# Channels in pairs: a convolution's cross-patch part on half of TensorE's rows, and its hidden tensor stored in wider packets

## The chip, the cores and the metric

The kernel runs on all 8 cores of one Trainium2 chip, one image of the batch per core, with no exchange between them. The metric is the device time of the slowest core in microseconds (us). A core has TensorE (matmuls, and the loads of their weights beside them), VectorE, ScalarE, GpSimd, and SyncE, which issues all DMAs of this kernel in one queue.

## The reference

For each image x (64 channels, 256 x 256, fp32):

```python
x = conv1x1(x, w_in) + b_in                   # 64 -> 256 channels
xp = patches of 8 x 8
x = irfft2(rfft2(xp) * fft_filter)            # a circular convolution inside each patch
x = depthwise_conv7x7(x, w_dw) + b_dw         # 256 channels, reaches into the patches around
x = gelu(x)
x = conv1x1(x, w_out) + b_out                 # 256 -> 64
```

## The kernel before

The filter in a patch and the 7 x 7 taps are both linear, so they are merged into one "composite" per channel: it maps the 64 pixels of a patch onto the 14 x 14 pixels that the taps reach. fp32 values are split in two parts, `hi` (rounded to TensorE's fp32r) and `lo` (the rest), and a product is taken as hi·hi + lo·hi + hi·lo.

**First stage** (`conv_in_beside_composites`). 16 strips of 16 pixel rows. Each is loaded, split, multiplied by w_in and copied from PSUM to `h_first` or `h_last`; `store` writes a strip's h to DRAM in 8 DMAs (lines 183 to 188), 15 strips of 16 (the last stays in `h_last`). Between these sets of matmuls the units of the composites are worked off.

**Middle stage** (`composites_applied_then_conv_out`, until `g` is stored). A loop over 256 channels, in 64 groups of `GRP` = 4. A frame of h is a block of 16 x 8 pixels: 128 pixels on 128 partitions, 16 x 32 blocks of it along the columns. A channel's output has 128 pixels on the partitions and 17 x 34 blocks. Per channel:

- VectorE adds the bias and rounds (`hi`, line 768), takes the rest (`lo`, line 776), copies half of both to partitions 0 to 63 (`beside` line 777, `low` line 781). Twice per group it makes the low part of the next group's composites (`elo`, line 736).
- ScalarE casts the other half of `low` and `beside` (line 651), twice per group the composites (`ehi`, line 659), and takes the gelu of the finished channel (line 682).
- TensorE (line 616) makes 18 matmuls: 12 for the part `over` (two x-halves of the composite, three products, two PSUM banks) and 6 for the part `under`, which is what the composite's last six rows reach: 48 output pixels, one block further down.
- GpSimd copies the last strip of h and makes the low part of the composites' last rows.
- SyncE goes through the groups in one order: load h of group k+2 (`load_h`, line 513; two buffers), load the composites of group k+4 (`load_e`, line 501; three DMAs into three buffers), then `store_g(k)`: four small DMAs as each gelu ends, and two large ones.

**Last stage.** 128 steps of w_out's product, bound to other lines and not edited.

## Time and profile before

| | |
|---|---|
| median of 3 runs | 1362.66 us (1361.86 to 1368.04) |
| profiled execution | 1363.37 us; span of its slowest core 1361.6 us |
| TensorE, VectorE, ScalarE, GpSimd busy | 90%, 79%, 73%, 8% of the span |
| DMA | 338.07 MB, 248 GB/s over the span |
| first stage | 0 to about 404 us |
| middle stage | matmuls from 424.2 us, last channel begun before 1093 us |

Times are those of the slowest core, core 7. Shares of busy time are averages over three stages with different limits; a matmul's busy time includes its way through the array, so that TensorE's 90% isn't 90% of its peak. A queue or a wait is read in its own stage.

### The profile page before, as it was taken

The numbers are of one execution on the slowest core, as the hardware profiler recorded it, in microseconds if no ns is written. First come the engines' busy times: TensorE is split into PE (matmuls) and PEld (weight loads), VectorE is DVE, ScalarE is ACT, GpSimd is POOL, SyncE is SP. The second block draws the span as 40 slices with busy tenths as digits, with TensorE's granted clock in tenths as the row PEclk, the third lists the DMA queues.
The fourth block names the chain that finished last, engine by engine and source line by source line (L and its number), as shares of the span: only waits on it lengthen the run. The fifth ranks groups of instructions, "written<-read, shape, count | busy, mean of one in ns | idle before, by whom it ended". The sixth has DMA issues, their size and how long they took to land.

```text
span 1361.6 us, 23444 instructions; the slowest of 8 cores (1343.5 to 1361.6 us)
## 1 busy us (share of the span) xinstructions
PE 1219.4 (90%) x8464; PEld 1089.8 (80%) x8464; DVE 1076.9 (79%) x1672; ACT 989.0 (73%) x1390; POOL 111.6 (8%) x197
## 2 busy tenths in 40 slices
PE   2999999999965999999989999989999978887776
PEld 2999999999965989898989999989999944433332
DVE  4657666676756989888989998988998969998887
ACT  2546555555635888878978887878888868887775
POOL 0000000000001111111112111111111100000000
PEclk9878887778876888788878887878887878998999
DMA  8499999899976988898989988889898679999994
GB/s 181 94 277 263 245 272 286 208 288 257 265 214 163 262 230 248 235 229 241 262 231 254 259 244 236 262 231 239 242 265 242 186 239 340 328 330 324 325 314 124
DMA packets 257240, 338.07 MB, mean 248 GB/s; under 512 B 14860, under 2 KB 199782, under 8 KB 250086
## 3 DMA queue, kind: packets, MB, share of 16 engines
q1 hardware_dynamic: 257126, 336.57, 88.6%
q8 instruction: 69, 1.13, 0.4%
q14 instruction: 45, 0.37, 0.1%
HBM read 174.77 MB, written 153.09 MB: 241 GB/s over the span
## 4 chain that ended last, share of the span: by engine, by line
DMA 29%; DVE 26%; PE 7%; issue 4%; ACT 3%; SPq 1%; ACTq 0%
DMA sp_h<-hidden 24%; DVE sp_lo L776 7%; DVE sp_hi L768 5%; DMA y<-h_last 5%; PE out_ps L616 4%; PE out_ps L631 3%; DVE sp_beside L777 3%; DVE sp_elo L736 3%; DVE h_last L795 3%; DVE out_graw L792 3%; DVE sp_low L781 3%; ACT out_ghi L699 2%; DMA sp_eraw<-composites 1%; DVE out_direct L792 1%; SPq L510 0%
## 5 line engine op out<-in xcount | busy, mean ns | idle before, releaser
L616 PE MATMUL out_ps<-sp_hi,sp_ehi 128*128 128x272 f32 (+1 forms) x1024 | 322.1, 315 | 48.9 <-DVE sp_low L781 48.9
L616 PE MATMUL out_ps<-sp_hi,sp_elo 128*128 128x272 f32 (+1 forms) x1024 | 316.9, 309 | 0.0
L616 PE MATMUL out_ps<-sp_lo,sp_ehi 128*128 128x272 f32 (+1 forms) x1024 | 316.6, 309 | 0.0
L616 PEld LDWEIGHTS out_ps<-sp_hi,sp_ehi 128*128 128x128 f32 x1024 | 224.7, 219 | 60.8 <-DVE sp_low L781 31.0
L651 ACT CAST sp_low<-sp_hi 64x512 fp32r<-64x512 f32 x256 | 164.5, 643 | 91.5 <-DVE sp_hi L768 85.8
L616 PE MATMUL out_ps<-sp_low,sp_ehi 128*48 128x238 f32 (+3 forms) x1024 | 227.6, 308 | 0.0
L616 PEld LDWEIGHTS out_ps<-sp_lo,sp_ehi 128*128 128x128 f32 x1024 | 227.1, 222 | 0.0
L616 PEld LDWEIGHTS out_ps<-sp_hi,sp_elo 128*128 128x128 f32 x1024 | 224.4, 219 | 0.0
L631 PE MATMUL out_ps<-out_ghi,out_w_parts 128*64 128x512 f32 x512 | 173.5, 422 | 50.6 <-DVE out_graw L792 41.6
L776 DVE SCALAR_TENSOR_TENSOR sp_lo<-sp_h,sp_b_in,sp_hi 128x512 fp32r<-128x512 f32 x256 | 192.2, 751 | 4.6
L682 ACT ACTIVATE sp_g<-out_ps,sp_b_dw 128x561 f32<-128x561 f32 x256 | 186.1, 727 | 8.9 <-PE out_ps L616 5.1
L768 DVE TENSOR_SCALAR sp_hi<-sp_h,sp_b_in 128x512 fp32r<-128x512 f32 x256 | 130.0, 508 | 68.0 <-DMA sp_h<-hidden 55.1
L238 PE MATMUL in_psx<-in_w_hi,in_xsplit 128*128 128x256 f32 x512 | 155.8, 330 | 22.5 <-DVE in_xsplit L354 15.5
L631 PEld LDWEIGHTS out_ps<-out_ghi,out_w_parts 128*64 128x64 f32 x512 | 65.2, 143 | 131.1 <-DVE out_graw L792 84.2
L651 ACT CAST sp_beside<-sp_hi 64x512 fp32r<-64x512 f32 x256 | 163.4, 638 | 0.0
L616 PE MATMUL out_ps<-sp_beside,sp_elo_under 128*48 128x238 f32 (+1 forms) x512 | 159.6, 312 | 0.0
L792 DVE TENSOR_TENSOR out_graw<-out_graw,out_ghi 128x1024 fp32r<-128x1024 f32 x112 | 136.3, 1227 | 23.6 <-ACT out_ghi L699 22.2
L239 PE MATMUL in_psx<-in_w_lo,in_xsplit 128*128 128x256 f32 x512 | 145.9, 310 | 0.0
L616 PEld LDWEIGHTS out_ps<-sp_low,sp_ehi 128*48 128x48 f32 x1024 | 139.0, 137 | 0.2
L238 PEld LDWEIGHTS in_psx<-in_w_hi,in_xsplit 128*128 128x128 f32 x512 | 115.5, 226 | 25.0 <-issue 17.9
L702 ACT ACTIVATE h_last<-out_ps,out_bias 64x512 f32<-64x512 f32 x64 | 82.3, 1286 | 51.4 <-PE out_ps L631 38.3
L239 PEld LDWEIGHTS in_psx<-in_w_lo,in_xsplit 128*128 128x128 f32 x512 | 116.1, 227 | 0.0
(68 smaller groups left out, 2037.3 us busy)
## 6 DMA issues: line engine op xcount, KB each, us to landing
sp_h<-hidden SPq DMA_DIRECT2D x64, 960.0 KB, 11.6
out_graw<-gelu SPq DMA_DIRECT2D x54, 1056.0 KB, 14.0
gelu<-sp_g SPq DMA_DIRECT2D x64, 726.0 KB
hidden<-in_h_first SPq DMA_DIRECT2D x64, 512.0 KB, 5.0
hidden<-h_last SPq DMA_DIRECT2D x56, 512.0 KB, 6.7
sp_eraw<-composites SPq DMA_DIRECT2D x128, 196.0 KB, 7.1
in_xs<-x SPq DMA_DIRECT2D x32, 512.0 KB, 8.5
y<-h_last SPq DMA_DIRECT2D x16, 1024.0 KB, 12.9
```

What stands on the lines that cost most here:

```text
L238: pe.matmul(out, lhs, real(whi[:, :]), start=True, stop=False)
L239: mm = pe.matmul(out, lhs, real(wlo[:, :]), start=False, stop=True)
L616: mm = pe.matmul(bank[0:reached, r0 + dy - t0:r1 + dy - t0, 0:cols], real(e.rearrange("p y x -> p (y x)")), real(v[:, c % V_SLOTS, r0:r1, ...
L631: mm = pe.matmul(y_ps[0:D, q % NB].rearrange("p (t c) -> p t c", c=BX), real(w_parts[:, f, a]), real(v[:, f]), start=i == 0, stop=i == len ...
L651: done = act.copy(real(t[64:128, c % V_SLOTS, :, PAD:PAD + BX]), src)
L682: act.activation(g[:, k % 2, j], ps[:, c % BUFS, AT:AT + TY * TROW].rearrange("p (t c) -> p t c", c=TROW)[:, :, 0:TX], ACT.Gelu, bias=b_dw ...
L702: act.activation(dst, src, ACT.Identity, bias=bias[:, 0:1]).then_inc(y_out[0], 1)
L736: dve.tensor_tensor(real(elo[:, k % E_SLOTS, :, dx, :, 0:cols]), comp, ehi[:, k % E_SLOTS, :, dx, 0:BLK_Y, 0:cols], ALU.subtract).then_inc ...
L768: dve.tensor_scalar(real(big), src, in_bias, None, ALU.add).then_inc(h_hi, 1)
L776: dve.scalar_tensor_tensor(real(rest), src, in_bias, big, ALU.add, ALU.subtract).then_inc(h_lo, 1)
L777: dve.tensor_copy(real(beside[0:64, slot, :, 2 * PAD:2 * PAD + BX]), hi[64:128, slot, :, inside]).then_inc(lower_dve, 1)
L792: dve.tensor_tensor(real(window(q)), window(q), ghi[:, q % HI_SLOTS], ALU.subtract).then_inc(g_lo, 1)
```

## The change

**Pairs by parity.** Channel c's frame no longer has copies on other partitions. The part that reaches across is taken for an even and an odd channel together: for the even one as before, below its frame (`under`: partitions 64 to 127 of h, 6 rows of pixels, 48 outputs), for the odd one, whose frame in the output begins eight pixel rows higher, above it (`above`: partitions 0 to 63, 128 outputs). An under and an above alternate, on different halves of the rows and always in different PSUM banks (`1 - b` against `b`, and the banks' border one block later for odd channels, so that both have the same columns). The tiles `low`, `beside`, `elo_under` and the instructions that fill them are gone. The composites are loaded once, to partitions 64 to 127, and cast and differenced in four parts per group. `hi` and `lo` have 4 slots (3 before), h has 3 buffers (2 before). `store_g` issues five large DMAs per group (2 before).

**h in DRAM.** It is laid out for eight channels (`HGRP`), so that a store writes runs of 1024 bytes (512 before). `load_h` takes four of the eight: 15 runs of 512 bytes per partition, where it took 7680 bytes in one.

**Order.** The first loads are h of group 0, composites 0, the biases, composites 1, h of group 1, composites 2. In the loop the composites of group k+3 are loaded (k+4 before).

```diff
-                sp.dma_start(h_view[u, :, c0 // GRP:c1 // GRP, :],
-                             hs[u % 2][:, c0:c1, :].rearrange("p (g j) b -> p g (j b)", j=GRP)
+                sp.dma_start(h_view[u, :, c0 // HGRP:c1 // HGRP, :],
+                             hs[u % 2][:, c0:c1, :].rearrange("p (g j) b -> p g (j b)", j=HGRP)
...
-    SPLIT_T = BY // 2
-    AT = BANK - SPLIT_T * TROW
+    SPLIT_T = (BY // 2, BY // 2 + 1)
+    AT = [BANK - split * TROW for split in SPLIT_T]
...
             def load_e(k):
...
-                for parts, r0, y0 in ((slice(0, 64), 0, 0), (slice(64, 128), PATCH, 0), (slice(0, 64), BLK_Y, PATCH)):
-                    rows = SPREAD - y0
-                    sp.dma_start(dst[parts, r0 * row:(r0 + rows) * row],
-                                 e_dram[k][:, y0 * row:]).then_inc(e_loaded[k % E_SLOTS], DMA)
+                wait(sp, e_lo, 4 * (k - E_SLOTS + 1))
+                sp.dma_start(eraw[64:128, k % E_SLOTS].rearrange("p r c x -> p (r c x)"), e_dram[k]
+                             ).then_inc(e_loaded[k % E_SLOTS], DMA)
 
             def load_h(k):
-
-                wait(sp, h_lo, GRP * (k - 1))
-                sp.dma_start(h[:, k % 2, 0:STORED].rearrange("p y j b -> p (y j b)"),
-                             h_dram[k].rearrange("p y j b -> p (y j b)")).then_inc(h_loaded[k % 2], DMA)
+                wait(sp, h_lo, GRP * (k - H_SLOTS + 1))
+                sp.dma_start(h[:, k % H_SLOTS, 0:STORED].rearrange("p y j b -> p y (j b)"),
+                             h_dram[k // 2, :, :, k % 2 * GRP:(k % 2 + 1) * GRP].rearrange("p y j b -> p y (j b)")
+                             ).then_inc(h_loaded[k % H_SLOTS], DMA)
...
             for k in range(GROUPS):
-                if k + 2 < GROUPS:
-                    load_h(k + 2)
-                if k + E_SLOTS + 1 < GROUPS:
-                    load_e(k + E_SLOTS + 1)
+                if k + H_SLOTS - 1 < GROUPS:
+                    load_h(k + H_SLOTS - 1)
+                if k + E_SLOTS < GROUPS:
+                    load_e(k + E_SLOTS)
                 store_g(k)
...
+            terms = [(dx, e, v) for dx in (1, 0) for e, v in ((ehi, hi), (ehi, lo), (elo, hi))]
+            pe.wait_ge(zero, 14)
             for c in range(C):
...
+                pe.wait_ge(h_lo, c + 1)
+                pe.wait_ge(e_lo, 4 * (k + 1))
                 wait(pe, g_done, c - BUFS + 1)
...
+                for b in range(2):
+                    for m, (dx, e, v) in enumerate(terms):
+                        product(c, b, slice(0, 128), OVER_AT[c % 2], BLK_Y, c % 2, dx, e, v, m == 0, False)
+                if c % 2 == 0:
+                    continue
+                for b in range(2):
+                    for m, (dx, e, v) in enumerate(terms):
+                        last = m == len(terms) - 1
+                        under = product(c - 1, 1 - b, slice(64, 128), BESIDE_AT[0], BESIDE, 1, dx, e, v, False, last)
+                        above = product(c, b, slice(0, 64), BESIDE_AT[1], BLK_Y, 0, dx, e, v, False, last)
+                under.then_inc(mm_done, 1)
+                above.then_inc(mm_done, 1)
...
+            def composite_hi(k, d, half):
+                act.wait_ge(e_loaded[k % E_SLOTS], DMA * (k // E_SLOTS + 1))
                 wait(act, mm_done, (k - E_SLOTS + 1) * GRP)
...
+                if k + AHEAD < GROUPS:
+                    composite_hi(k + AHEAD, j % 2, 1 - j // 2)
...
+                if k + 1 < GROUPS:
+                    composite_lo(k + 1, j % 2, 1 - j // 2)
 
                 dve.wait_ge(h_hi, c + 1)
                 dve.scalar_tensor_tensor(real(rest), src, in_bias, big, ALU.add, ALU.subtract).then_inc(h_lo, 1)
-                dve.tensor_copy(real(beside[0:64, slot, :, 2 * PAD:2 * PAD + BX]), hi[64:128, slot, :, inside]
-                                ).then_inc(lower_dve, 1)
```

TensorE's order in the middle stage, one of a channel's two banks before (rows of output partitions x columns; `sp_` marks the middle stage's tiles):

```order
L616 MATMUL out_ps<-sp_hi,sp_ehi 128x272
L616 MATMUL out_ps<-sp_lo,sp_ehi 128x272
L616 MATMUL out_ps<-sp_hi,sp_elo 128x272
L616 MATMUL out_ps<-sp_hi,sp_ehi 128x8x32
L616 MATMUL out_ps<-sp_lo,sp_ehi 128x8x32
L616 MATMUL out_ps<-sp_hi,sp_elo 128x8x32
L616 MATMUL out_ps<-sp_low,sp_ehi 48x238
L616 MATMUL out_ps<-sp_low,sp_ehi 48x7x32
L616 MATMUL out_ps<-sp_beside,sp_elo_under 48x238
```

And after, from an odd channel's second bank on into the part that it shares with the even one:

```order
L602 MATMUL out_ps<-sp_hi,sp_ehi 128x8x32
L602 MATMUL out_ps<-sp_lo,sp_ehi 128x8x32
L602 MATMUL out_ps<-sp_hi,sp_elo 128x8x32
L602 MATMUL out_ps<-sp_hi,sp_ehi 48x306
L602 MATMUL out_ps<-sp_hi,sp_ehi 128x306
L602 MATMUL out_ps<-sp_lo,sp_ehi 48x306
L602 MATMUL out_ps<-sp_lo,sp_ehi 128x306
L602 MATMUL out_ps<-sp_hi,sp_elo 48x306
L602 MATMUL out_ps<-sp_hi,sp_elo 128x306
L602 MATMUL out_ps<-sp_hi,sp_ehi 48x9x32
L602 MATMUL out_ps<-sp_hi,sp_ehi 128x9x32
```

Six narrow matmuls per channel over all 128 rows have become 24 per pair of channels over 64 rows each, 48 and 128 outputs in turn.

VectorE's order for one channel before:

```order
L768 TENSOR_SCALAR sp_hi<-sp_h,sp_b_in 128x16x32
L736 TENSOR_TENSOR sp_elo<-sp_eraw,sp_ehi 128x4x128
L776 SCALAR_TENSOR_TENSOR sp_lo<-sp_h,sp_b_in,sp_hi 128x16x32
L777 CAST sp_beside<-sp_hi 64x16x32
L781 CAST sp_low<-sp_lo 64x16x32
```

And for two channels after:

```order
L751 TENSOR_SCALAR sp_hi<-sp_h,sp_b_in 128x16x32
L725 TENSOR_TENSOR sp_elo<-sp_eraw,sp_ehi 64x4x112
L759 SCALAR_TENSOR_TENSOR sp_lo<-sp_h,sp_b_in,sp_hi 128x16x32
L751 TENSOR_SCALAR sp_hi<-sp_h,sp_b_in 128x16x32
L725 TENSOR_TENSOR sp_elo<-sp_eraw,sp_ehi 64x4x14x6
L759 SCALAR_TENSOR_TENSOR sp_lo<-sp_h,sp_b_in,sp_hi 128x16x32
```

Both copies are gone, and each channel has a difference over 64 partitions, where every second one had one over 128.

## Rows read from the trace of the kernel before

**Rows 1.** The slowest core: its span and mean granted clock

```profile
core 7: 1361.6 us, clock 0.825
```

**Rows 2.** Core 7 by stage: window, length, five engines, clock, DMA

```profile
0.00:404.00 404.00, 363.94 (x3088) 359.15 (x3088) 253.99 (x312) 213.27 (x301) 1.02 (x6) 0.82 0.92 238
424.00:1092.00 668.00, 644.90 (x4599) 627.79 (x4600) 589.80 (x1148) 567.60 (x890) 108.85 (x188) 0.80 0.87 238
1094.00:1340.00 246.00, 198.19 (x728) 96.69 (x729) 213.58 (x182) 193.75 (x185) 0.00 (x0) 0.92 0.94 310
```

**Rows 3.** The middle window again, on core 0

```profile
424.00:1092.00 668.00, 614.86 (x4492) 583.08 (x4491) 571.73 (x1117) 556.33 (x871) 103.54 (x182) 0.97 0.87 237
```

**Rows 4.** The page, part 4: the chain that ended last, by line

```profile
DMA sp_h<-hidden 24%; DVE sp_lo L776 7%; DVE sp_hi L768 5%; DMA y<-h_last 5%; PE out_ps L616 4%; PE out_ps L631 3%; DVE sp_beside L777 3%; DVE sp_elo L736 3%; DVE h_last L795 3%; DVE out_graw L792 3%; DVE sp_low L781 3%; ACT out_ghi L699 2%
```

**Rows 5.** That chain in order of time: start, length, what

```profile
411.11 10.05 DMA sp_eraw<-composites
```

**Rows 6.** VectorE groups of the middle stage: count, busy us, mean ns, idle

```profile
L776 DVE SCALAR_TENSOR_TENSOR sp_lo<-sp_h,sp_b_in,sp_hi 128x512 fp32r<-128x512 f32 x256 | 192.2, 751 | 4.6
L768 DVE TENSOR_SCALAR sp_hi<-sp_h,sp_b_in 128x512 fp32r<-128x512 f32 x256 | 130.0, 508 | 68.0 <-DMA sp_h<-hidden 55.1 <-DMA sp_b_dw<-b_dw_r 5.5 <-PE out_ps L616 0.3
L781 DVE CAST sp_low<-sp_lo 64x512 fp32r<-64x512 f32 x256 | 113.4, 443 | 0.0
L777 DVE CAST sp_beside<-sp_hi 64x512 fp32r<-64x512 f32 x256 | 108.4, 423 | 8.0
L736 DVE TENSOR_TENSOR sp_elo<-sp_eraw,sp_ehi 128x512 fp32r<-128x512 f32 x64 | 55.3, 865 | 7.1 <-ACT sp_ehi L659 7.1
L736 DVE TENSOR_TENSOR sp_elo<-sp_eraw,sp_ehi 128x384 fp32r<-128x384 f32 x64 | 35.4, 553 | 0.0
```

**Rows 7.** ScalarE groups of the middle stage, same columns

```profile
L682 ACT ACTIVATE sp_g<-out_ps,sp_b_dw 128x561 f32<-128x561 f32 x256 | 186.1, 727 | 8.9 <-PE out_ps L616 5.1 <-DMA gelu<-sp_g 0.3
L651 ACT CAST sp_low<-sp_hi 64x512 fp32r<-64x512 f32 x256 | 164.5, 643 | 91.5 <-DVE sp_hi L768 85.8
L651 ACT CAST sp_beside<-sp_hi 64x512 fp32r<-64x512 f32 x256 | 163.4, 638 | 0.0
L659 ACT CAST sp_ehi<-sp_eraw 128x704 fp32r<-128x704 f32 x64 | 51.4, 804 | 21.3 <-DMA sp_eraw<-composites 19.8
L659 ACT CAST sp_ehi<-sp_eraw 128x528 fp32r<-128x528 f32 x64 | 42.3, 660 | 1.5
```

**Rows 8.** The waits of core 7: who for whom, total, times, longest

```profile
DVE sp_hi L768 <- DMA sp_h<-hidden: 55.1, 44, 4.0
ACT in_h_first L313 <- DMA hidden<-in_h_first: 25.3, 7, 5.2
```

**Rows 9.** TensorE in one channel of the middle stage: start, length, operation

```profile
704.29 0.32 PE L616 MATMUL out_ps<-sp_hi,sp_ehi 128*128 128x272 f32 x1
...
704.99 0.31 PE L616 MATMUL out_ps<-sp_hi,sp_elo 128*128 128x256 f32 x1
705.12 0.48 PE L616 MATMUL out_ps<-sp_low,sp_ehi 128*48 128x306 f32 x2
705.42 0.33 PE L616 MATMUL out_ps<-sp_beside,sp_elo_under 128*48 128x306 f32 x1
705.58 0.31 PE L616 MATMUL out_ps<-sp_hi,sp_ehi 128*128 128x272 f32 x1
...
706.76 0.32 PE L616 MATMUL out_ps<-sp_hi,sp_ehi 128*128 128x272 f32 x1
```

**Rows 10.** TensorE in the first stage, fourteen narrow matmuls in a row

```profile
151.82 2.01 PE L265 MATMUL in_tp<-in_wdw_mov,in_tap_tab 128*128 128x192 f32 x14
```

**Rows 11.** Two stores issued by SyncE, same columns

```profile
701.07 1.09 SPq L529 DMA_DIRECT2D gelu<-sp_g  x2
```

**Rows 12.** DMA issues of the middle stage: count, KB each, median us to landing

```profile
sp_h<-hidden SPq DMA_DIRECT2D x64, 960.0 KB, 11.6
sp_eraw<-composites SPq DMA_DIRECT2D x128, 196.0 KB, 7.1
```

More of the change, by code:

```diff
@@ L37 @@
 GRP = 4
+HGRP = 8
 BANK = 512
@@ L590, in _, with product @@
         def _(pe):
-            pe.wait_ge(zero, 13)
+            def product(c, b, parts, at, rows, down, dx, e, v, start, stop):
+                k, j = divmod(c, GRP)
+                split = SPLIT_T[c % 2]
+                t0, t1 = ((0, split), (split, TY))[b]
+                first = AT[c % 2] if b == 0 else BANK
+                bank = ps[:, c % BUFS, first:first + (t1 - t0) * TROW].rearrange("p (t c) -> p t c", c=TROW)
+                r0, r1 = max(t0 - down, 0), min(t1 - down, BY)
+                c0, cols = ((PAD, BX), (0, TROW))[dx]
+                at += j * E_ROWS
+                weights = e[parts, k % E_SLOTS, dx].rearrange("p j r x -> p (j r x)")
+                return pe.matmul(bank[0:rows * BLK_X, r0 + down - t0:r1 + down - t0, 0:cols],
+                                 real(weights[:, at * BLK_X:(at + rows) * BLK_X]),
+                                 real(v[parts, c % V_SLOTS, r0:r1, c0:c0 + cols]), start=start, stop=stop,
+                                 skip_group_check=True)
@@ L716, in _ @@
[L716 to L727 removed]
+            pool.wait_ge(h_put, 1)
@@ new lines, in _ @@
+            for t in (elo,):
+                nc.gpsimd.memset(t[0:64, :, :, :, SPREAD:E_ROWS], 0.0).then_inc(zero, 1)
+                nc.gpsimd.memset(t[64:128, :, :, :, 0:PATCH], 0.0).then_inc(zero, 1)
+                nc.gpsimd.memset(t[0:64, :, 1, :, 0:SPREAD, LAST:], 0.0).then_inc(zero, 1)
+                nc.gpsimd.memset(t[64:128, :, 1, :, PATCH:ROWS_R, LAST:], 0.0).then_inc(zero, 1)
+            pool.wait_ge(zero, 14)
+            for k in range(1, GROUPS):
+                put_last(k)
@@ L749, in _ @@
-            for t in (hi, lo, low, beside):
-                dve.memset(t[:, :, :, 0:PAD], 0.0).then_inc(zero, 1)
-                dve.memset(t[:, :, :, PAD + BX:ROW], 0.0).then_inc(zero, 1)
-            dve.memset(beside[0:64, :, :, PAD:2 * PAD], 0.0).then_inc(zero, 1)
-            dve.wait_ge(zero, 13)
+                dve.tensor_tensor(real(elo[64 * half:64 * half + 64, k % E_SLOTS, d, :,
+                                           PATCH * half:PATCH * half + SPREAD, 0:cols]), comp,
+                                  ehi[64:128, k % E_SLOTS, d, :, PATCH:ROWS_R, 0:cols], ALU.subtract).then_inc(e_lo, 1)
@@ new lines, in _ @@
+            for parity in range(2):
+                dve.memset(ps[:, parity::2, AT[parity] + BY * TROW:AT[parity] + TY * TROW], 0.0).then_inc(zero, 1)
+            dve.memset(ehi[0:64, :, :, :, SPREAD:E_ROWS], 0.0).then_inc(zero, 1)
+            dve.memset(ehi[64:128, :, :, :, 0:PATCH], 0.0).then_inc(zero, 1)
+            dve.memset(ehi[0:64, :, 1, :, 0:SPREAD, LAST:], 0.0).then_inc(zero, 1)
+            dve.memset(ehi[64:128, :, 1, :, PATCH:ROWS_R, LAST:], 0.0).then_inc(zero, 1)
+            for t in (hi, lo):
+                for at in (0, PAD + BX):
+                    dve.memset(t[:, :, :, at:at + PAD if at == 0 else ROW], 0.0).then_inc(zero, 1)
@@ L769, in _ @@
                 if c == 0:
[L770 to L773 removed]
+                    for part in range(4):
+                        composite_lo(0, part % 2, 1 - part // 2)
+                if k + 1 < GROUPS:
+                    composite_lo(k + 1, j % 2, 1 - j // 2)
                 dve.wait_ge(h_hi, c + 1)
                 dve.scalar_tensor_tensor(real(rest), src, in_bias, big, ALU.add, ALU.subtract).then_inc(h_lo, 1)
[L777 to L781 removed]
             dve.wait_ge(w_loaded, 2 * DMA)
```

154 lines of the change are left out of this document (48 added, 106 removed).

## The prediction

> **What bounds the kernel now.** The span and clock of the slowest core come first [rows 1]: 1361.6 us of the execution's own 1363.37, at a mean granted clock of 0.825. The windows cut that span into three stages [rows 2]: the first to about 404 us, the middle one to about 1093, and the last. The diff touches the h transfers of the first stage and nearly everything of the middle one; the code of the last stage is only moved in memory.
>
> In the middle window the DMA engines are busy 0.87 of the time, TensorE 645 of 668 us, VectorE 590. On core 0, which was granted 0.97 instead of 0.80, TensorE's busy time falls to 615 us but the same window holds no more channels: 571.7 us of VectorE against 589.8 [rows 2, 3]. So TensorE's clock does not set the pace. The chain of waits says what does: 24% of it is the load of h, and VectorE's five operations follow [rows 4]. Their sum is the pace. A group of four channels costs VectorE 4 x (0.751 + 0.508 + 0.443 + 0.423) + 0.865 + 0.553 = 9.92 us [rows 6]; 64 groups are 635 us of the 668, and 55.1 us is its wait for h [rows 8] (part of which fell before this window or under the end of the operation before). TensorE comes close behind: one channel goes from 704.29 to 706.76, 2.47 us, 9.88 us per group [rows 9]. ScalarE has 4 x (0.727 + 0.643 + 0.638) + 0.804 + 0.660 = 9.50 us [rows 7]. Three engines lie within 5% of each other, and DMA is near them. What counts is not which one is relieved but which one is not.
>
> **VectorE and ScalarE.** On VectorE the copies to low and beside vanish (0.866 us per channel). Instead of two differences over 128 partitions with 512 and 384 elements it takes four over 64 partitions, two with 448 and two with 336. 448 lies between 0.865 and 0.553 us, 336 at or below 0.553: 0.71 and 0.55 by position. A group becomes 4 x 1.259 + 2 x (0.71 + 0.55) = 7.56 us. ScalarE loses the two casts (1.281 us per channel); its composites go by the slope between 528 elements (0.660) and 704 (0.804), 0.82 ns each, so 448 take 0.59 and 336 take 0.50: 4 x 0.727 + 2 x 1.09 = 5.09 us per group. Both are now far from the bound, and GpSimd's differences, never in the chain, go too.
>
> **TensorE.** Before, a channel streams 12 matmuls of 272 or 256 columns (3168) and 6 narrow ones of 306, 288, 238 or 224 (1600): 4768 columns in 2.47 us, 1.93 columns per ns [rows 9]. After, the 3168 stay. The part beside them becomes 24 matmuls for a pair of channels, 12 on partitions 64 to 127 and 12 on partitions 0 to 63, equally long in pairs and never in one PSUM bank. If the two of a pair stream at the same time, two channels pay 3168 columns for them, one channel 1584: 4752 in all, 2.46 us, 9.84 per group. If they follow each other, one channel pays 3168 more, 6336 in all. No row of before shows two matmuls on different halves of the rows, so the cost lies between 2.46 and 6336/1.93 = 3.28 us. I take the lower end: each half has its own rows, its own data and its own bank, and the engine already works on two things at once: 628 us of weight loads lie beneath 645 us of matmuls [rows 2].
>
> The Trainium skill, page "TensorE: Matmul & The Clock Gate", Part 3, says that matmuls on different row groups run at the same time; by it the sum would be the lower end. Its page "TensorEngine Tiling (Array Packing)", Key Properties, says that a change of tiling mode drains the engine; the two of a pair have 48 and 128 output columns, so by it every one of them might pay a drain.
>
> Weight loads are the next limit. Fourteen matmuls of only 192 columns take 2.01 us [rows 10]; without the tail of one (0.31 [rows 9]) that is 0.13 us each, where the stream of 192 needs 0.10. So a load of 128 columns takes 0.13 us, and one of 48 about 0.05 by proportion. If the two loads of a pair go one after another, a pair takes 0.18 us instead of 264/1.93 = 0.137; if in parallel, the stream still hides them. I take parallel, by the same reasoning, with less confidence.
>
> **The load of h.** It now reads 15 pieces of 512 bytes per partition where it read one of 7680: 1792 packets more per group, 114,688 in all. Per packet I compare the stages [rows 2]: the first moves mostly 512-byte packets at 238/0.92 = 259 GB/s of full share, the last mostly long ones at 310/0.94 = 330. On one of 16 engines 512 bytes take 31.6 against 24.8 ns, 6.8 ns of overhead. That makes 114,688 x 6.8 / 16 = 49 us more DMA time. Against it, the composites are read once (14 rows) and not three times (34 rows): from 196 KB [rows 12] to 20/14 of it, 280 KB, less per group, 18.4 MB, 56 us at 330 GB/s. The share stays where it is.
>
> Its timing changes more. Load k+2 waited for the last difference of group k, so it left four channels (9.9 us) before it was needed and took 11.6 [rows 12]. With three buffers it waits only behind SyncE's stores of group k-1. Count from the end of TensorE's last pair of that group. Two gelus and a composite (2.0 us) and six DMA issues come first, 0.55 us each (two take 1.09 [rows 11]), 3.3 in all: the load leaves at 5.3 and lands at 16.9. VectorE may touch its first channel once TensorE is three pairs on, at 14.8, and must deliver at 19.7; its 1.9 us of work end at 18.8. It fits by 0.9 us. The composites fit as narrowly: those of group k+2 now leave one group later than before, right behind a load of h, at 5.6 - 9.8 = -4.2 us. They land near 7.7, and ScalarE stands still until then; the gelu behind them ends at 7.7 + 0.59 + 0.73 = 9.0 and is due for TensorE at 9.8. I allow 15 us of waits over the stage for landings that are late.
>
> **The sum.** Middle stage: 256 x 2.46 = 630, plus 15, is 645 against 668: -23. Its start: TensorE begins at 424, 20 us into the stage, and 10.05 of these are the first composites, in flight behind both h loads [rows 5]; they now go second and wait for no memset of the raw tile: -5 (bounds 0 and -10). First stage: 120 stores of h go in 512 packets of 1024 bytes, not 1024 of 512: 61,440 fewer, 61,440 x 6.8 / 16 = 26 us of DMA time. It helps only where an engine waits for it, at most the 25.3 us of [rows 8], while TensorE is busy 364 of the 404 us: -8 (bounds 0 and -25). 1363.4 - 23 - 5 - 8 = 1327; the median of the runs is 0.7 below the profiled execution. I predict 1328 us.
>
> **The rivals.**
> - The loads of weights go one after another: 6 x 0.044 us more per channel, 68 us, 1396. For it: loads of 128 columns already set the pace of the narrow matmuls. Against: the two loads touch different rows. Chance 0.12.
> - The other side, the pairs do not overlap. The stage goes by 3.28 us per channel, 210 us more, less the waits that then have room: about 1525. It decides from little: with 1.93 columns per ns the gain is used up once the pairs lose 36 us, a sixth of their overlap. For it: no row shows the overlap. Chance 0.20. With a drain at every change of shape it would be far worse, 12 matmuls of 0.31 us after 1.64 us, 5.4 us per channel and over 2000 us. Against that, changes from 128*128 to 128*48 and back leave no gap: 704.99 to 705.12 is 256 columns, 705.42 to 705.58 is 306 [rows 9]. Chance 0.03. (The rule of the Trainium skill's page "TensorEngine Tiling (Array Packing)" named above would have it so.)
> - The loads come late after all, as their margins are under 1 us: the stage keeps the pace of 10.4 us per group, and only the start and the first stage gain: 1350, or as before. Chance 0.12.
>
> **How the numbers follow.** The forecast has 0.53, its own range 1303 (all of the 25 us in the first stage and a full 10 at the start) to 1345. The range of 1303 to 1400 takes in the late loads and the serial weight loads, and leaves out the missing overlap. Within 0.5% (7 us, about what a measurement can tell) lies only a part of the late loads. Faster 0.66, same 0.06, slower 0.28.
>
> **What the profile would show.** Right: under and above matmuls that start within a few ns of each other, 24 of them in about 1.65 us; VectorE near 7.6 us and ScalarE near 5.1 per group; TensorE's idle time in the stage under 20 us. Wrong: starts spaced by 0.13 us (no overlap) or 0.09 (serial loads); ScalarE's composites waiting for their DMA while TensorE waits for gelu; h landing later than 13 us.

## The result: 3.2% slower, and the profile after

Before: 1362.26 us (median of 4 runs). After: 1409.36 us (1401.95 to 1412.16). The ratio is 1.0316, 95% interval 1.0279 to 1.0353. The forecast was 1328 us, its range ended at 1400. In some executions of either kernel the cores of one die are granted a clock near 0.82 and not 0.96, in the profiled one of the kernel before (cores 4 to 7) and in one of the four after among them, so that the clocks of the two profiles don't tell the kernels apart.

The slowest core's span, then the middle window on it (columns as in [rows 2]):

```profile
core 3: 1405.8 us, clock 0.962
```

```profile
424.00:1092.00 668.00, 614.14 (x5605) 572.55 (x5605) 403.68 (x698) 292.99 (x465) 16.73 (x58) 0.98 0.84 199
```

VectorE fell from 590 to 404 us in that window, ScalarE from 568 to 293. The DMA engines are still busy 0.84 of the time, but move 199 GB/s where they moved 238 [rows 2]. The first matmul of the stage stands at 404.6 us on this core, the last at 1134.3: 730 us instead of 669 (424.3 to 1093.2 on core 7 before). The stage is slower although every compute engine in it got its relief.

The chain that ended last, by line:

```profile
DMA sp_eraw<-composites 48%; DMA y<-h_last 6%; DVE h_last L772 3%; PE out_ps L602 3%; PE out_ps L637 3%; DVE out_graw L769 2%; ACT out_ghi L693 1%; ACT sp_ehi L656 1%; DVE out_direct L769 1%; DMA sp_b_dw<-b_dw_r 1%; DVE sp_elo L725 0%; DMA out_direct<-sp_g 0%; DVE sp_lo L759 0%; ACT h_last L696 0%; SPq L558 0%
```

Before, the head of this row was the load of h with 24% [rows 4]; now half of the span is the load of the composites. The waits (who for whom, total us, times, longest) say the same:

```profile
ACT sp_ehi L656 <- DMA sp_eraw<-composites: 392.6, 63, 14.2
DVE sp_hi L751 <- DMA sp_h<-hidden: 175.4, 61, 5.7
PE out_ps L602 <- DVE sp_lo L759: 76.7, 44, 22.3
ACT sp_g L676 <- PE out_ps L602: 25.3, 8, 4.4
```

ScalarE waits 393 us for composites and only 25 us for finished channels: its gelus stand behind a cast whose data is not there. Before, the wait for h was 55.1 us [rows 8]. DMA issues (KB, median us to landing), for comparison with [rows 12], and SyncE's own timeline over more than one group:

```profile
sp_h<-hidden SPq DMA_DIRECT2D x64, 960.0 KB, 11.4
sp_eraw<-composites SPq DMA_DIRECT2D x64, 196.0 KB, 11.6
```

```profile
698.99 0.59 SPq L516 DMA_DIRECT2D sp_h<-hidden  x1
699.62 6.49 SPq L511 DMA_DIRECT2D sp_eraw<-composites  x1
706.44 2.58 SPq L525 DMA_DIRECT2D out_direct<-sp_g  x4
709.06 4.60 SPq L530 DMA_DIRECT2D gelu<-sp_g  x5
713.71 0.59 SPq L516 DMA_DIRECT2D sp_h<-hidden  x1
714.34 2.96 SPq L511 DMA_DIRECT2D sp_eraw<-composites  x1
```

SyncE has hardly a gap: 11 us in the 620 from 430 to 1050 us. One issue, that of the composites right behind the h load, takes 6.49 and 2.96 us here (median 3.4 over the stage), where two stores took 1.09 us together before [rows 11]. (The time to landing is counted from the start of the issue and so holds the issue itself.)

The waits close into a loop. SyncE issues the composites of a group only behind the stores of g of the group four earlier; they land; ScalarE casts the first part of them before it takes its next gelu; and the last gelu of the group releases the next stores. One turn of this loop serves two groups. In ScalarE's rows one turn goes from the end of the gelu at 706.73 through the issue at 714.34 above, which landed at 726.71, to 731.96:

```profile
706.00 0.73 ACT L676 ACTIVATE sp_g<-out_ps,sp_b_dw 128x561 f32<-128x561 f32 x1
726.73 0.57 ACT L656 CAST sp_ehi<-sp_eraw 64x448 fp32r<-64x448 f32 x1 [7.61 <-DMA sp_eraw<-composites]
731.23 0.73 ACT L676 ACTIVATE sp_g<-out_ps,sp_b_dw 128x561 f32<-128x561 f32 x1
```

Means over the stage on this core: 6.0 us from the last gelu to the issue, 11.7 to the landing, 5.3 to the last gelu behind it, 22.9 in all or 11.5 us per group. The 5.3 are never below 5.25, ScalarE's own work for a group and the small gaps in it: the loop has no slack. 64 x 11.5 is 736 us; the stage took 730.

### The profile page after: what moved, and what is told of

Its sections match the earlier page's. It is cut to its first block, busy times and chain, and to the rows that moved or that the text cites. A ratio compares the mean times of both kernels' runs of the same rounds, so it can differ in the third digit from the quotient of the medians.

```text
span 1405.8 us, 25423 instructions; the slowest of 8 cores (1380.1 to 1405.8 us)
## 1 busy us (share of the span) xinstructions
PE 1213.0 (86%) x10000; PEld 1056.1 (75%) x10000; DVE 929.9 (66%) x1283; ACT 739.0 (53%) x1006; POOL 23.1 (2%) x73
## 4 chain that ended last, share of the span: by engine, by line
DMA 54%; DVE 7%; PE 5%; issue 3%; ACT 3%; SPq 0%; ACTq 0%; DVEq 0%
DMA sp_eraw<-composites 48%; DMA y<-h_last 6%; DVE h_last L772 3%; PE out_ps L602 3%; PE out_ps L637 3%; DVE out_graw L769 2%; ACT out_ghi L693 1%; ACT sp_ehi L656 1%; DVE out_direct L769 1%; DMA sp_b_dw<-b_dw_r 1%; DVE sp_elo L725 0%; DMA out_direct<-sp_g 0%; DVE sp_lo L759 0%; ACT h_last L696 0%; SPq L558 0%
## 5 line engine op out<-in xcount | busy, mean ns | idle before, releaser
L602 PE MATMUL out_ps<-sp_hi,sp_ehi 128*128 128x272 f32 (+9 forms) x2048 | 518.1, 313 | 76.8 <-DVE sp_lo L759 76.7
L602 PE MATMUL out_ps<-sp_lo,sp_ehi 128*128 128x272 f32 (+9 forms) x2048 | 497.3, 297 | 0.0
L602 PE MATMUL out_ps<-sp_hi,sp_elo 128*128 128x272 f32 (+9 forms) x2048 | 495.7, 296 | 0.0
L602 PEld LDWEIGHTS out_ps<-sp_hi,sp_ehi 128*128 128x128 f32 (+2 forms) x2048 | 327.9, 175 | 121.8 <-DVE sp_lo L759 63.9
L656 ACT CAST sp_ehi<-sp_eraw 64x448 fp32r<-64x448 f32 (+1 forms) x256 | 135.7, 532 | 397.4 <-DMA sp_eraw<-composites 392.6
L602 PEld LDWEIGHTS out_ps<-sp_hi,sp_elo 128*128 128x128 f32 (+2 forms) x2048 | 339.1, 176 | 0.0
L602 PEld LDWEIGHTS out_ps<-sp_lo,sp_ehi 128*128 128x128 f32 (+2 forms) x2048 | 337.5, 176 | 0.0
L725 DVE TENSOR_TENSOR sp_elo<-sp_eraw,sp_ehi 64x448 fp32r<-64x448 f32 (+1 forms) x256 | 144.1, 564 | 92.1 <-ACT sp_ehi L656 87.9
L693 ACT CAST out_ghi<-out_graw 128x1024 fp32r<-128x1024 f32 x112 | 113.1, 1057 | 0.7
L266 PE MATMUL in_tp<-in_wdw_mov,in_tap_tab 128*128 128x192 f32 (+2 forms) x784 | 104.4, 288 | 0.0
## 6 DMA issues: line engine op xcount, KB each, us to landing
sp_h<-hidden SPq DMA_DIRECT2D x64, 960.0 KB, 11.4
```

The costliest lines, as they stand in the source:

```text
L266: mm = pe.matmul(tp[a % 2][:, at // BANK, at % BANK:at % BANK + wide], real(tap_tab[:, (X * 2 * ROWS + t) * 2 * PATCH:][:, 0:128]), real(w ...
L602: return pe.matmul(bank[0:rows * BLK_X, r0 + down - t0:r1 + down - t0, 0:cols], real(weights[:, at * BLK_X:(at + rows) * BLK_X]), real(v[p ...
L656: act.copy(real(ehi[64 * half:64 * half + 64, k % E_SLOTS, d, :, PATCH * half:PATCH * half + SPREAD, 0:comp.shape[3]]), comp).then_inc(e_h ...
L693: act.copy(real(ghi[:, q % HI_SLOTS]), window(q)).then_inc(g_hi, 1)
L725: dve.tensor_tensor(real(elo[64 * half:64 * half + 64, k % E_SLOTS, d, :, PATCH * half:PATCH * half + SPREAD, 0:cols]), comp, ehi[64:128, ...
```

## Experiments

Fourteen kernels. Ratios are to the kernel before, with the 95% interval. The first theory (A) was that the h load's small pieces fill the queue and hold SyncE; its first rival (B), that the composites are asked for one group too late; another (C), that the pairs cost too much.

**1. The h load in one piece.** `HGRP` is 4 in the changed kernel; everything else stays.

```diff
-HGRP = 8
+HGRP = 4
...
-                sp.dma_start(h[:, k % H_SLOTS, 0:STORED].rearrange("p y j b -> p y (j b)"),
-                             h_dram[k // 2, :, :, k % 2 * GRP:(k % 2 + 1) * GRP].rearrange("p y j b -> p y (j b)")
-                             ).then_inc(h_loaded[k % H_SLOTS], DMA)
+                sp.dma_start(h[:, k % H_SLOTS, 0:STORED].rearrange("p y j b -> p (y j b)"),
+                             h_dram[k].rearrange("p y j b -> p (y j b)")).then_inc(h_loaded[k % H_SLOTS], DMA)
```

> The changed kernel with h in DRAM laid out for four channels again: stores of 512 bytes, loads of 7680 bytes in one piece; the pairs are kept. Theory A (the 1920 pieces of a load of h fill the DMA queue, so that SyncE's next issue, the composites, stands for 3.4 us and SyncE's issues alone take the 11.2 us of a group): the composites' issue falls below 1 us, SyncE has idle time again, and the time is 1325 to 1345 us, as predicted for the pairs. Rival B (the composites come late because they are issued one group later than before, whatever the pieces): ScalarE's wait for them stays near 390 us and the time at 1385 to 1410. Rival C (the pairs themselves cost too much on TensorE): 1380 or more, without ScalarE's wait.

Measured: 1366.35 us, 1.0025 (0.9988 to 1.0063). The loss of 43 us is gone, the gain has not come. The issue of the composites is short again, yet ScalarE still waits for them:

```profile
710.06 0.88 SPq L511 DMA_DIRECT2D sp_eraw<-composites  x1
```

```profile
ACT sp_ehi L655 <- DMA sp_eraw<-composites: 334.1, 63, 13.7
```

So there is more than one cause, and none of the three expectations is met. The loop is still closed, at 5.5 + 10.5 + 5.5 us, 10.7 per group.

**2. The pieces alone, in the kernel before.** Only the layout of h for eight channels, with the load in 15 pieces.

```diff
-                             h_dram[k].rearrange("p y j b -> p (y j b)")).then_inc(h_loaded[k % 2], DMA)
+                             h_dram[k // 2, :, :, k % 2 * GRP:(k % 2 + 1) * GRP].rearrange("p y j b -> p y (j b)")
+                             ).then_inc(h_loaded[k % 2], DMA)
```

> The kernel before with only the layout of h changed: stores of 1024 bytes, loads in 15 pieces of 512 bytes per partition; no pairs. Theory A: the issue behind each load of h stands for about 3 us, the wait for h grows and the middle stage with it: 1375 to 1410 us. Rival B: the composites keep their four groups of lead here, so the time is that of before or up to 10 us less from the first stage, 1350 to 1365. If the wider stores help the first stage as estimated, its end moves forward by about 8 us in either case.

Measured: 1498.74 us, 1.1012 (1.0966 to 1.1058): 136 us for an edit whose DMA time the prediction put at 49, and 89 above the upper end of what was expected. h lands 14.6 us after its issue, and SyncE is full: the three loads of composites behind it take 7.5 to 9.2 us to issue.

```profile
701.31 9.16 SPq L512 DMA_DIRECT2D sp_eraw<-composites  x3
710.51 2.43 SPq L527 DMA_DIRECT2D out_direct<-sp_g  x4
```

**3. Which property of the pieces.** Kernel 1, with h contiguous in DRAM, but each row in SBUF followed by 4 unused bytes, so that the load falls into 15 pieces of 512 bytes again.

```diff
-h = n.sbuf("h", [128, H_SLOTS, BY, GRP, BX])
+h = n.sbuf("h", [128, H_SLOTS, BY, GRP * BX + 1])
```

> The kernel with pairs and h in DRAM for four channels, stored in 512 bytes; the load of h reads a contiguous 7680 bytes per partition but writes them into rows of SBUF that lie 4 bytes apart, so that it is made of 15 pieces of 512 bytes. If the size of the pieces is what costs the changed kernel its time, the middle stage is as long as the changed kernel's and the time is 1395 to 1415 (its first stage stays that of h_for_four, 4 us later). If it is their distance of 1024 bytes in DRAM, the time is that of h_for_four, 1355 to 1375.

Measured: 1414.05 us, 1.0371 (1.0344 to 1.0398), 48 us over kernel 1: the loss of 43 is back. It is the size of the pieces, not their distance in DRAM.

**4. The composites before h, in the changed kernel's loop.**

```diff
-                if k + H_SLOTS - 1 < GROUPS:
-                    load_h(k + H_SLOTS - 1)
                 if k + E_SLOTS < GROUPS:
                     load_e(k + E_SLOTS)
+                if k + H_SLOTS - 1 < GROUPS:
+                    load_h(k + H_SLOTS - 1)
```

> The changed kernel with SyncE issuing the composites of group k+3 ahead of the load of h of group k+2 instead of behind it. Theory A in its strong form (SyncE's issues in all are the pace): the block of about 3 us moves to the issue behind the load of h, the first small store, and the time stays within 1395 to 1415. Theory A in its weak form (only the lateness of the composites counts) and rival B: the composites land about 3 us or more earlier, ScalarE's wait for them falls by half or more, and the time is 1340 to 1370.

**5. The composites one group earlier, in the changed kernel.**

```diff
-                if k + E_SLOTS < GROUPS:
-                    load_e(k + E_SLOTS)
+                if k + E_SLOTS + 1 < GROUPS:
+                    load_e(k + E_SLOTS + 1)
```

> The changed kernel with the composites loaded for group k+4 as before the change (same buffers, so that SyncE waits for VectorE's differences of group k+1). Rival B: the old lead is back, ScalarE's wait for the composites falls below 50 us and the time to 1340 to 1370. Theory A, strong form: SyncE now also waits for the differences, its order still holds the pace, 1395 to 1440.

Measured: 1390.39 us, 1.0218 (1.0169 to 1.0268), and 1399.93 us, 1.029 (1.0249 to 1.0332). Kernel 4's waits:

```profile
DVE sp_hi L751 <- DMA sp_h<-hidden: 231.1, 59, 6.0
ACT sp_ehi L656 <- DMA sp_eraw<-composites: 89.4, 50, 15.8
```

The wait for composites falls to 89 us (to 20 in kernel 5) and that for h grows to 231 (246); the stage moves 203 and 199 GB/s. With the pieces in the queue, the order decides who is late. In kernel 4, in the same one queue but ahead of h, the composites land 5.3 us after their issue (11.6 behind it), and now the small store behind h is held, 3.1 us in the median. In both kernels SyncE is full, with gaps of 4 and 2 us in 620: its own time, 11.2 and 11.4 us per group with the held issue in it, is the pace here. Kernel 5 comes out as theory A's strong form had it, kernel 4 5 us below that.

**6. Kernel 1 with the edit of kernel 5.**

> Pairs kept, h in DRAM for four channels again, and the composites loaded for group k+4 as before. Theory A' (the loads' 512-byte pieces cost DMA throughput, and what is left is TensorE's own pace): in the run with h for four an unstalled pair of channels takes 5.11 us, of which 0.37 us lie at the two changes between 128 and 64 rows; 128 pairs are 654 us, and with a start near 403 us and a last stage of 268 the time is 1330 to 1345 us. ScalarE's wait for the composites is below 50 us. Rival B (a lead of one group for the composites is all that counts): the same time, but then the changed kernel with the lead alone would have gained too, and it did not. Rival F (something else in DMA holds 10.5 us per group): 1355 to 1370 as without the lead.

Measured: 1344.69 us against 1364.52, 0.986 (0.9838 to 0.9883), faster than both kernels. Now TensorE is the bound: it is busy 653 us of the window and waits for VectorE 29.6 us in all, 22.7 of them once, where the changed kernel had 614 and 76.7.

```profile
424.00:1092.00 668.00, 653.14 (x6051) 610.17 (x6047) 441.69 (x752) 324.65 (x506) 17.29 (x60) 0.99 0.83 216
PE out_ps L602 <- DVE sp_lo L759: 29.6, 8, 22.7
```

So rival B was the second cause: with pieces absent, the group's delay of the composites costs 1366 - 1345 = 21 us.

**7. and 8. What the pairs cost TensorE.** Both are kernel 6 with the 24 matmuls of a pair of channels in another order: first in two halves, each behind its bank's 128-row matmuls (four changes of rows per pair of channels instead of two), then all twelve unders before the twelve aboves.

```diff
                 for b in range(2):
                     for m, (dx, e, v) in enumerate(terms):
                         product(c, b, slice(0, 128), OVER_AT[c % 2], BLK_Y, c % 2, dx, e, v, m == 0, False)
-                if c % 2 == 0:
-                    continue
-                for b in range(2):
+                    if c % 2 == 0:
+                        continue
                     for m, (dx, e, v) in enumerate(terms):
```

> As four_and_ahead, but TensorE takes the part on 64 rows in two halves, after the odd channel's first bank and after its second: four changes between 128 and 64 rows per pair of channels instead of two, the same 48 matmuls. If a change of rows costs what the gaps show (0.37 us for two), a pair takes 5.48 us and the time is 40 to 47 us more than four_and_ahead. If the gaps have another cause (the first matmul of a channel, a wait), the time is the same within 5 us.

```diff
                         under = product(c - 1, 1 - b, slice(64, 128), BESIDE_AT[0], BESIDE, 1, dx, e, v, False, last)
+                for b in range(2):
+                    for m, (dx, e, v) in enumerate(terms):
+                        last = m == len(terms) - 1
                         above = product(c, b, slice(0, 64), BESIDE_AT[1], BLK_Y, 0, dx, e, v, False, last)
```

> As four_and_ahead, but TensorE makes the 12 matmuls on partitions 64 to 127 first and then the 12 on partitions 0 to 63, so that no two neighbours lie on different rows. If neighbours on different rows run at the same time and this was worth 12 matmuls, the part on 64 rows grows from 1.77 us to 3.2 to 3.4 us per pair of channels and the time by 180 to 210 us. If the overlap needs no neighbours, nothing changes.

Measured: 1389.29 us, 1.0192 (1.0166 to 1.0218), 45 us over kernel 6; and 1486.03 us, 1.0899 (1.0873 to 1.0926), 141 us over it. The second is less than the 180 to 210 expected, for one reason that its trace shows:

```profile
705.46 0.41 PE L602 MATMUL out_ps<-sp_hi,sp_ehi 64*128 64x306 f32 x2
705.68 0.35 PE L602 MATMUL out_ps<-sp_lo,sp_ehi 64*48 64x224 f32 x2
705.79 0.38 PE L602 MATMUL out_ps<-sp_hi,sp_elo 64*48 64x224 f32 x2
```

The first three aboves still run beside the last three unders (x2). Where the halves alternate all twelve are hidden.

**9. and 10. One store over more DMA engines.** The store of g over 88 partitions is cut into 8 and 80, in the changed kernel and in kernel 6.

```diff
-                (0, slice(FIRST_PX + DIRECT, PX), slice(FIRST_PX + DIRECT, PX), 0),
+                (0, slice(FIRST_PX + DIRECT, FIRST_PX + DIRECT + 8), slice(FIRST_PX + DIRECT, FIRST_PX + DIRECT + 8), 0),
+                (0, slice(FIRST_PX + DIRECT + 8, PX), slice(FIRST_PX + DIRECT + 8, PX), 0),
```

> The changed kernel with one store of g, that of 88 partitions, cut into one of 8 and one of 80. Theory (the middle stage is bound by the DMA engines' throughput, and the work is unevenly spread over the 16 because 88 partitions divide over 11 of them only): the spread gets even, the stage gains up to 5% of its DMA time, about 1375 us. Rival (the bound is the number of pieces in the h load, which is spread evenly already, or SyncE's time, to which a sixth store is added): 1400 to 1412 us, with the wait for composites as long as before.

> The fastest version so far (h laid out for four channels, the composites one group earlier), with the same cut of the store. TensorE is saturated in its middle stage, so a more even spread of DMA can only take away single waits: 1340 to 1345 us, a ratio to the kernel before of 0.983 to 0.986. If something is lost by a sixth issue per group on SyncE: 1346 to 1350.

Measured: 1403.26 us, 1.0254 (1.0197 to 1.0312), and 1349.24 us, 0.9855 (0.9798 to 0.9912). The first interval overlaps the changed kernel's own, the second kernel 6's: no effect that these runs can tell.

**11. The loads of h on a queue of their own.** In the changed kernel ScalarE issues them, at the first channel of each group; the pieces stay 512 bytes.

```diff
         @block.scalar
         def _(act):
+            def load_h(k):
+                wait(act, h_lo, GRP * (k - H_SLOTS + 1))
+                act.dma_start(...)
...
             for c in range(C):
                 k, j = divmod(c, GRP)
+                if j == 0 and k + H_SLOTS - 1 < GROUPS:
+                    load_h(k + H_SLOTS - 1)
```

> The changed kernel with the loads of h in the loop issued by ScalarE from a queue of its own instead of by SyncE; the pieces stay 512 bytes. Theory A in its strict form (SyncE is held at the issue behind the 1920 pieces of the h load, and that holds the composites back): SyncE is free, the composites are issued on time, ScalarE's wait for them falls from 393 us to under 150, and the time is 1365 us or less. Rival (the DMA engines can't move these pieces faster, whoever issues them): 1395 to 1415 us, at about 200 GB/s in the middle stage, and the wait only moves to another transfer.

Measured: 1340.67 us against 1367.27, 0.9815 (0.9765 to 0.9864). The same pieces, the same bytes, 69 us less than the changed kernel. The middle window on core 3 (its stage runs from 400.4 to 1057 us), SyncE, and the issues:

```profile
424.00:1092.00 668.00, 656.70 (x6033) 609.35 (x6032) 455.24 (x757) 333.49 (x514) 17.02 (x59) 0.99 0.80 222
```

```profile
706.63 0.49 SPq L511 DMA_DIRECT2D sp_eraw<-composites  x1
707.17 5.71 SPq L525 DMA_DIRECT2D out_direct<-sp_g  x4
712.92 4.12 SPq L530 DMA_DIRECT2D gelu<-sp_g  x5
```

```profile
sp_h<-hidden ACTq DMA_DIRECT2D x62, 960.0 KB, 7.9
sp_eraw<-composites SPq DMA_DIRECT2D x64, 196.0 KB, 5.7
```

h lands in 7.9 us instead of 11.4, the composites in 5.7 instead of 11.6, their issue takes 0.49 us in the median, and the four direct stores again have room to wait for their gelus. The DMA engines move 222 GB/s at a share of 0.80; they were not the limit at 199 and 0.84. The expected rival, a limit of the engines, falls. The loop has opened: behind the landing 10.3 us pass to the last gelu, twice what ScalarE needs, and the stage goes at 10.23 us per group, TensorE's own pace.

**12. Is it SyncE's time or the shared queue?** The changed kernel with h still on SyncE, but the four direct stores issued by ScalarE, each behind its gelu.

```diff
-                    sp.dma_start(direct[c:c + 1, f].rearrange("o l t c -> o l (t c)"),
...
+                act.wait_ge(g_done, c + 1)
+                act.dma_start(direct[p:p + 1, f].rearrange("o l t c -> o l (t c)"),
```

> The changed kernel with h and composites still in SyncE's one queue, but the four small stores per group issued by ScalarE. It takes 2.4 us or more of the 11.2 us that SyncE needs for a group, and leaves h and composites behind one another. If SyncE's time per group is the bound: 1340 to 1365 us, ScalarE's wait for composites under 150 us. If it is that h and composites share a queue, so that the composites are held behind the pieces of h: 1390 to 1410 us, with the wait above 250 us.

Measured: 1392.86 us, 1.0206 (1.0142 to 1.0269). SyncE now has gaps, and the issue behind h takes as long as ever:

```profile
704.75 6.21 SPq L511 DMA_DIRECT2D sp_eraw<-composites  x1
713.86 4.18 SPq L523 DMA_DIRECT2D gelu<-sp_g  x5
```

From 710.96 to 713.86 SyncE stands idle, and the wait for composites is still 269.8 us. Of the 69 us of kernel 11 this brings 17. So SyncE's throughput alone isn't the pace. But the edit doesn't relieve SyncE alone: ScalarE, which stands in the loop, now issues four stores per group, 0.51 us each, and waits for its own gelus before them.

```profile
ACT sp_ehi L649 <- ACT sp_g L669: 110.9, 173, 0.9
```

In the loop the way from the last gelu to the issue falls from 6.0 to 4.6 us, ScalarE's part rises from 5.3 to 7.2, and the landing stays at 11.0: 22.8 us, as in the changed kernel (the profiled execution, 1405.9 us, is the slowest of four). What this kernel shows is that the landing behind the pieces in one queue stays long when SyncE has time to spare; what SyncE's time alone is worth it doesn't show.

**13. and 14. The second queue without the pairs.** The kernel before, and kernel 2, with `load_h` issued by ScalarE behind the cast of the next group's first channel.

```diff
                 if c + AHEAD < C:
                     lower_from_hi(c + AHEAD)
+                if j == 1 and k + 2 < GROUPS:
+                    load_h(k + 2)
```

> The kernel before, with one edit: ScalarE issues the loads of h from a queue of its own; frames, layout and VectorE's work stay. If the gain of the changed kernel on two queues (0.9815) comes only from the second queue, this one gains as much: VectorE's 9.92 us per group remain the floor of the middle stage, 635 us against 668, and 55 us of waits for h go, so 1330 to 1340 us. If the pairs are worth something of their own, this stays above that: its sums leave 9.9 us per group for three engines at once, 1345 to 1362 us.

> The kernel before with h laid out for eight channels (15 pieces of 512 bytes per partition, 1498.74 us when SyncE issued everything) and the loads of h on ScalarE's queue. Theory (it isn't the pieces that cost, but that they stand in one queue with the composites and hold SyncE's issues): most of the 136 us comes back, 1345 to 1385 us. Rival (the DMA engines can't move the pieces at this kernel's bytes, which are 18 MB more than the changed one's): 1440 us or more.

Measured: 1383.05 us, 1.0115 (1.0074 to 1.0157), and 1410.08 us, 1.0327 (1.0282 to 1.0372). The second queue alone makes the kernel before slower, which neither side of its expectation had: now ScalarE, with 9.5 us of work per group, waits for stores of g.

```profile
ACT sp_g L688 <- DMA gelu<-sp_g: 87.0, 50, 3.7
```

Why these stores land later there was not pursued. So a second queue alone doesn't bring the 1.85% of kernel 11, at least not when ScalarE, itself full, has to issue on it; that kernel 6 gains 1.4% with one queue points to the relief of the engines. And the pieces, which cost 136 us in a shared queue (kernel 2), cost 1410 - 1383 = 27 us in one of their own; kernel 14 lies above the 1345 to 1385 of its theory and below its rival. In kernel 14 h lands no earlier than in kernel 2, 14.3 us against 14.6. What the trace shows changed is SyncE's time: the three loads of composites are issued in some 2 us, not 7.5 to 9.2, and it stands idle 296 of 620 us, where in kernel 2 it was 2.

```profile
702.15 1.77 SPq L512 DMA_DIRECT2D sp_eraw<-composites  x3
```

A price per piece can be read from the queues' rows (packets, MB, share of 16 engines' span), of kernel 11, then of kernel 13, then of kernel 14:

```profile
q10 hardware_dynamic: 120032, 60.95, 18.5%
```

```profile
q10 hardware_dynamic: 8928, 60.95, 15.5%
```

```profile
q10 hardware_dynamic: 120032, 60.95, 20.0%
```

Kernel 11 against 13: 0.185 x 16 x 1345.6 - 0.155 x 16 x 1382.7 = 554 us of engine time for 111,104 more packets, 5.0 ns each. Kernel 14 against 13, which differ in the pieces alone: 0.200 x 16 x 1407.4 - 0.155 x 16 x 1382.7 = 1075 us, 9.7 ns each. So it isn't one price, and what sets it is not shown.

## Why the prediction was wrong, point by point

- **VectorE and ScalarE: near, and both far from the bound as forecast.** Per group VectorE takes 4 x (0.484 + 0.753) + 2 x (0.622 + 0.506) = 7.20 us (forecast 7.56), ScalarE 4 x 0.732 + 2 x (0.577 + 0.486) = 5.05 (5.09), by their rows:

```profile
L759 DVE SCALAR_TENSOR_TENSOR sp_lo<-sp_h,sp_b_in,sp_hi 128x512 fp32r<-128x512 f32 x256 | 192.9, 753 | 8.3
L751 DVE TENSOR_SCALAR sp_hi<-sp_h,sp_b_in 128x512 fp32r<-128x512 f32 x256 | 123.9, 484 | 188.1 <-DMA sp_h<-hidden 175.4 <-DMA sp_b_dw<-b_dw_r 7.0 <-PE out_ps L602 5.7
L725 DVE TENSOR_TENSOR sp_elo<-sp_eraw,sp_ehi 64x448 fp32r<-64x448 f32 x128 | 79.6, 622 | 88.1 <-ACT sp_ehi L656 87.9
L725 DVE TENSOR_TENSOR sp_elo<-sp_eraw,sp_ehi 64x336 fp32r<-64x336 f32 x128 | 64.7, 506 | 4.0
L676 ACT ACTIVATE sp_g<-out_ps,sp_b_dw 128x561 f32<-128x561 f32 x256 | 186.9, 732 | 31.7 <-PE out_ps L602 25.3
L656 ACT CAST sp_ehi<-sp_eraw 64x448 fp32r<-64x448 f32 x126 | 72.7, 577 | 380.0 <-DMA sp_eraw<-composites 378.4
L656 ACT CAST sp_ehi<-sp_eraw 64x336 fp32r<-64x336 f32 x126 | 61.3, 486 | 3.1
```

- **The pairs overlap, and the weight loads stay hidden: right.** TensorE of kernel 11, core 3, where nothing holds it, from the last 128-row matmuls of a channel through the twelve pairs (x2) to the next channel:

```profile
700.12 0.30 PE L600 MATMUL out_ps<-sp_lo,sp_ehi 128*128 128x272 f32 x1
...
702.08 0.30 PE L600 MATMUL out_ps<-sp_lo,sp_ehi 128*128 128x256 f32 x1
702.21 0.29 PE L600 MATMUL out_ps<-sp_hi,sp_elo 128*128 128x256 f32 x1
702.44 0.42 PE L600 MATMUL out_ps<-sp_hi,sp_ehi 64*48 64x306 f32 x2
702.62 0.38 PE L600 MATMUL out_ps<-sp_lo,sp_ehi 64*48 64x306 f32 x2
702.77 0.38 PE L600 MATMUL out_ps<-sp_hi,sp_elo 64*48 64x306 f32 x2
...
703.80 0.36 PE L600 MATMUL out_ps<-sp_lo,sp_ehi 64*48 64x224 f32 x2
703.92 0.36 PE L600 MATMUL out_ps<-sp_hi,sp_elo 64*48 64x224 f32 x2
704.21 0.40 PE L600 MATMUL out_ps<-sp_hi,sp_ehi 128*128 128x272 f32 x1
704.44 0.30 PE L600 MATMUL out_ps<-sp_lo,sp_ehi 128*128 128x272 f32 x1
```

A pair of 306 columns takes 0.15 us, one of 224 0.12 at most: the stream's pace, with two loads of weights beneath. The rivals of serial loads and of no overlap are out.

- **A term that the sum did not have: the change of rows.** From 128 to 64 rows, 702.21 to 702.44 is 0.23 us where 256 columns take 0.13; back, 703.92 to 704.21 is 0.29 where 224 take 0.11, and the matmul behind it takes 0.23 for 0.13. That is 0.10 + 0.18 + 0.10 = 0.38 us per pair of channels, 49 us over 128 of them. Kernel 7 doubles it and pays 45 us. The prediction had priced a drain either at every matmul or nowhere. The Trainium skill's page "TensorEngine Tiling (Array Packing)", Key Properties, says that a change of tiling mode drains the engine: for the change between 128 and 64 rows these rows agree, at 0.10 to 0.28 us each; between 48 and 128 output columns no gap stands, neither in these pairs nor in [rows 9].

- **TensorE's pace: the columns right, the rate low.** Sixteen matmuls of 272 or 256 columns in a row take 2.09 us on this core (700.12 to 702.21), 2.0 columns per ns; the forecast's 1.93 came from a core with a clock of 0.80 [rows 2, 9]. 256 x 4752 / 2.0 is 608 us, and 49 make 657; kernel 11's stage takes 656. The forecast had 630 and 15 of waits: its rate took 22 us too many and hid part of the 49 that it lacked.

- **The start and the first stage: near, in part by luck.** The first matmul of the middle stage came at 412.9 us before and 399.6 after, means over eight cores: -13, the sum of the forecast's -8 and -5. On cores 0 to 3, whose clock was 0.96 in both profiles, it is 409.5 and 401.2, only -8. And kernels 1 and 3, which have the changed order but store h in runs of 512 bytes, begin at 404.1 and 403.9, so that the wider stores are worth some 4 us of the 8.

- **The step that failed: the load of h and SyncE's issues, in the count of the two margins.** The landing times on which the margins of 0.9 and 0.8 us stood were near: the composites were to land 11.9 us after their issue and landed in 11.6, h was to take 11.6 and took 11.4. "The share stays where it is" was near too (0.87, then 0.84), and the price per packet of 6.8 ns lies between the 5.0 and 9.7 read above. Two things failed. First "six DMA issues, 0.55 us each", the price of two stores carried over to every issue: from the last gelu to the issue of the composites 3.6 us were forecast and 6.0 passed. The five large stores take 4.1 to 4.6 (one of them, of 8 partitions, 2.0 by itself), and the issue behind the h load is held for 3.4, at times 6.5, and then the next stores are late too. In all, eleven issues at 0.55 would be 6 us of SyncE's time per group; they took 11.2, more than TensorE's 10.2. Second, the count of the composites ended at the first gelu behind their landing (9.0 against 9.8). Three more casts and gelus stand behind it before the next stores can leave. Carried round, the forecast's own terms give 3.6 + 11.9 + 5.1 = 20.6 us for two groups, where its TensorE needs 19.7: the loop would have set the pace without any late issue, at 10.3 us per group. Measured are 22.9 for two. The 15 us allowed for waits had to be 75.

- **The rival of late loads had the mechanism and the wrong price.** It said that the stage would keep its old pace and the time come to 1350. But nothing ties a late queue to the old pace of 10.4 us per group: the loop took 11.5, and the stage 730 us.

- **A step of the sum that doesn't close.** 1327 us less the 0.7 by which the median lies below the profiled execution is 1326 to 1327, not 1328; nothing hangs on it.

- **Two causes lay in it,** which the prediction took as one: the pieces in the shared queue (kernel 5 to kernel 6: 1400 to 1345, 55 us), and the composites asked for one group later (kernel 1 to kernel 6, 21 us). The changed kernel has both, and while the first rules, mending the second alone (kernel 5) gains less than 10.

The Trainium skill's page "DMA: Bandwidth & Descriptors", section "Issuing engines are not separate DMA queues", says that DMAs started by several engines share the same 16 DMA engines, and that starting them on several engines only saves the sequencer's time. The saving is seen here: SyncE's issue of the composites falls from 3.4 to 0.49 us, and in kernel 14, where h lands no earlier, it is the change that the trace shows. But it isn't all of kernel 11: counted from the end of their issue the composites land after 8.2 us in the changed kernel and 5.2 in kernel 11 (11.6 - 3.4, 5.7 - 0.49), and on this the measurement decides.

What stays open: whether the issue behind the pieces is held because the queue can hold only so many, or because one queue is served more slowly than two; and how the 69 us of kernel 11 divide between SyncE's time and the earlier landings. Kernel 11 changes both at once, and kernel 12 loads ScalarE.

## What to carry to other kernels

Before you split a long transfer into short pieces, look at what stands behind it in its queue: the pieces' own DMA time may be small (35 to 67 us here, from 5.0 and 9.7 ns over 16 engines) and what they do to the transfers behind them in the queue large (69 us less on two queues); give them a queue of their own on an engine with time to spare (on the kernel before's full ScalarE it cost 1.2%), or keep the transfer whole. Price an issue by the row of that issue, at its place in the queue, and not by another's. Where a transfer waits for stores, and the stores for work that waits for the transfer, count one whole turn, from the last gelu to the last gelu, and divide by the groups that it serves: a margin at one point of it proves nothing. When engines are relieved and the time doesn't follow, saturate the one that should be the bound (kernels 6 and 11) before you judge the relief; here it was worth 1.4 to 1.9%.

## What the runs showed of the hardware

- Matmuls on rows 64 to 127 and on rows 0 to 63, in different PSUM banks and with 48 and 128 outputs, run at the same time, both loads of weights hidden: 0.15 us for a pair of 306 columns. They do so too when they differ in columns (306 beside 224 in kernel 8).
- A change from 128 to 64 rows costs 0.10 us, the change back 0.28 with the matmul behind it.
- A DMA issue behind a load of 1920 pieces of 512 bytes in its queue takes 2.0 to 6.5 us, 3.4 in the median; with that load on another queue 0.49. A transfer of 196 KB lands in 11.6 us behind such a load, in 5.3 ahead of it in the same queue (kernel 4), and in 5.7 with the load on another (kernel 11).
- The time of a packet in its queue isn't one price: 5.0 or 9.7 ns for each further packet of 512 bytes, by kernels 11 and 14 against 13.
